# Equal destinations of a graph layer: a running sum over edges in order, in place of a mask product

## What was changed

While the first node phase runs, the edges of each tile are put in order of destination: a rank per edge (how many keys are smaller), a permutation mask of the ranks, and three bf16 products with it per tile, for the columns of edge numbers and for the rows of destinations. From the ordered rows a carry is made that is 1 where an edge has the destination of the one before it. In the edge phase a scan along the columns of h_pre then adds up equal destinations before the product with Wl, and the mask product, with the split of its operand, is dropped. The last edge of a destination, which holds the sum, goes to the node's row. The lookups of the counts use two bf16 products for a float32 one and four regions of two banks. The product of an edge tile goes round four banks and not two.

```diff
             def edge_product(l, t):
...
-                if e >= 2:
-                    pe.wait_ge(e_p_low, e - 1)
-                psum, rows = bank[4 + t % 2][0:EDGE_ROWS, :], slice(i * EDGE_ROWS, (i + 1) * EDGE_ROWS)
+                if t >= 4:
+                    pe.wait_ge(e_out, e - 3)
+                psum, rows = bank[4 + t % 4][0:EDGE_ROWS, :], slice(i * EDGE_ROWS, (i + 1) * EDGE_ROWS)
...
-            def edge_sum(l, t):
...
-                nc.tensor.matmul(psum, mask, p_low[0:EDGE_ROWS, t % 2, :], start=True, stop=False)
-                nc.tensor.matmul(psum, mask, p_high[0:EDGE_ROWS, t % 2, :], start=False, stop=True
-                                 ).then_inc(e_summed, 1)
...
+            def h_sum_of(l, g, m):
+
+                h = l * EDGE_TILES + g * GROUP + m
+                dve.wait_ge(e_h_pre, h + 1)
+                if h == 0:
+                    dve.wait_ge(carry_done, EDGE_TILES)
+                V.tensor_tensor_scan(h_pre[:, m % 2, :],
+                                     carry[:, g * GROUP:(g + 1) * GROUP, :].rearrange("p t e -> p (t e)"),
+                                     h_pre[:, m % 2, :], 0.0, ALU.mult, ALU.add).then_inc(e_h_sum, 1)
...
             def h_high_of(l, g, m):
-                act.wait_ge(e_h_pre, l * EDGE_TILES + g * GROUP + m + 1)
+                act.wait_ge(e_h_sum, l * EDGE_TILES + g * GROUP + m + 1)
...
             def edge_out(l, t):
                 e, slot = l * EDGE_TILES + t, t % OUT_RING
-                act.wait_ge(e_summed, e + 1)
+                act.wait_ge(e_product, e + 1)
...
+            def sort(t):
+
+                pe.wait_ge(perm_done, t + 1)
+                pe.wait_ge(number_b_done, t + 1)
+                if t == 0:
+                    pe.wait_ge(values_done, 4)
+                if t >= 1:
+                    pe.wait_ge(row_sorted, t)
+                order = perm[0:EDGE_ROWS, t % SORT_RING, :]
+                nc.tensor.matmul(bank[3][0:EDGE_ROWS, P + 4 * t:P + 4 * t + 4], order, values[0:EDGE_ROWS, t, :],
+                                 start=True, stop=True)
+                for a in range(2):
+                    last = nc.tensor.matmul(bank[3][:, 0:EDGE_ROWS], number_b[0:EDGE_ROWS, t % PLACE_RING, a, :],
+                                            order, start=(a == 0), stop=(a == 1))
+                last.then_inc(tile_sorted, 1)
...
             def lookup(t):
...
-                nc.tensor.matmul(bank[2 + t % 2][0:EDGE_ROWS, 0:P], reached[:, t % STEP_RING, :], count_steps[:],
-                                 start=True, stop=True).then_inc(looked_up, 1)
+                    pe.wait_ge(into_ready, 1)
+
+                step, q = t // LOOKUPS, t % LOOKUPS
+                if step >= 2:
+                    pe.wait_ge(count_read, (step - 1) * LOOKUPS)
+                for a in range(2):
+                    last = nc.tensor.matmul(bank[2 + step % 2][0:EDGE_ROWS, q * P:(q + 1) * P], reached[:, t % STEP_RING, :],
+                                            steps_b[:, a, :], start=(a == 0), stop=(a == 1))
+                last.then_inc(looked_up, 1)
...
+            def number_b_of(t):
...
+                for a in range(2):
+                    last = S.activation(number_b[0:EDGE_ROWS, t % PLACE_RING, a, :], ones[0:EDGE_ROWS, :],
+                                        ACT.Identity, scale=number[0:EDGE_ROWS, a, t:t + 1])
+                last.then_inc(number_b_done, 1)
+
+            def sorted_row(t):
+                act.wait_ge(tile_sorted, t + 1)
+                S.activation(dst_row[:, t, :], bank[3][:, 0:EDGE_ROWS], ACT.Identity).then_inc(row_sorted, 1)
...
+            def carry_of(t):
+
+                dve.wait_ge(row_sorted, t + 1)
+                V.tensor_tensor(carry[:, t, 1:EDGE_ROWS], dst_row[:, t, 1:EDGE_ROWS], dst_row[:, t, 0:EDGE_ROWS - 1],
+                                ALU.is_equal).then_inc(carry_done, 1)
...
                 for s in range(EDGE_TILES):
                     g, i = s // GROUP, s % GROUP
...
                     if g + 1 < GROUPS:
                         h_pre_of(l, g + 1, i)
-                    mask(l, s)
-                    if g + 1 < GROUPS:
+                        h_sum_of(l, g + 1, i)
                         h_low_of(l, g + 1, i)
-                    p_low_of(l, s)
```

More of the change, by code:

```diff
@@ L15 @@
 DMA = 16
-CONSTS = 7
+CONSTS = 8
 IN_RING = 8
@@ L23 @@
 HOT_RING = 4
+SORT_RING = 4
+PLACE_RING = 3
 STEP_RING = 4
@@ L47 @@
 STEP_RANK = 2
-STEP_PLACES = 43
-STEP_LOOKUP = 46
+STEP_SORT = 4
+STEP_SORTED = 45
+STEP_LOOKUP = 48
 LOOKUPS = 2
-STEP_SHARE = 70
+STEP_SHARE = 71
 def sage_kernel(nc, x_in, src_cols, dst_cols, dst_rows, weights, out):
@@ L100, in sage_kernel @@
         ident = sb("ident", [P, P], F32)
-        below = sb("below", [P, P], F32)
+        after = sb("after", [P, P], F32)
         column_no = sb("column_no", [P, P], F32)
@@ L116, in sage_kernel @@
         lo_f = sb("lo_f", [P, EDGE_TILES], F32)
-        earlier = sb("earlier", [P, EDGE_TILES], F32)
+        key_f = sb("key_f", [P, EDGE_TILES], F32)
+        place = sb("place", [P, EDGE_TILES], F32)
+        number = sb("number", [P, 2, EDGE_TILES], F32)
+        values = sb("values", [P, EDGE_TILES, 4], BF16)
+        in_order = sb("in_order", [P, EDGE_TILES, 4], F32)
+        sorted_src_f = sb("sorted_src_f", [P, EDGE_TILES], F32)
+        sorted_src = sb("sorted_src", [P, EDGE_TILES], I32)
+        sorted_number = sb("sorted_number", [P, EDGE_TILES], F32)
+        sorted_lo = sb("sorted_lo", [P, EDGE_TILES], F32)
+        continues = sb("continues", [P, EDGE_TILES], F32)
         to_spare = sb("to_spare", [P, EDGE_TILES], F32)
@@ L139, in sage_kernel @@
         rows_out = sb("rows_out", [P, OUT_RING, D], F32)
+        spare = [residual[:, i // 4, (i % 4) * P:(i % 4 + 1) * P] for i in range(9)]
+        rows_i = spare[0][0:EDGE_TILES, 0:EDGE_ROWS].bitcast(I32)
+        rows_f = spare[1][0:EDGE_TILES, 0:EDGE_ROWS]
+        row_keys = spare[2][0:EDGE_TILES, 0:EDGE_ROWS]
+        counts, count_steps, steps_lo_f = spare[3:6]
+        steps_i = [spare[i].bitcast(I32) for i in (6, 7)]
+        steps_b = spare[8].bitcast(BF16).rearrange("p (a c) -> p a c", a=2)
         xt_high = [sb(f"xt_high{i}", [P, K * GROUP_ROWS], F32R) for i in range(2)]
@@ L144, in sage_kernel @@
         h_pre = sb("h_pre", [P, 2, GROUP_ROWS], F32)
+        early = h_pre[:].rearrange("p a c -> p (a c)").bitcast(BF16)
+        nb_words, perm_words, reach_words = PLACE_RING * 2 * P, SORT_RING * EDGE_ROWS, STEP_RING * EDGE_ROWS
+        assert nb_words + perm_words + reach_words <= 4 * GROUP_ROWS
+        number_b = early[:, 0:nb_words].rearrange("p (r a c) -> p r a c", r=PLACE_RING, a=2)
+        perm = early[:, nb_words:nb_words + perm_words].rearrange("p (r c) -> p r c", r=SORT_RING)
+        reached = early[:, nb_words + perm_words:nb_words + perm_words + reach_words].rearrange(
+            "p (r c) -> p r c", r=STEP_RING)
         h_high = sb("h_high", [P, 2, K, GROUP_ROWS], F32R)
         h_low = sb("h_low", [P, 2, K, GROUP_ROWS], F32R)
-        p_high = sb("p_high", [P, 2, D], F32R)
-        p_low = sb("p_low", [P, 2, D], F32R)
         stats = sb("stats", [P, IN_RING, 6], F32)
@@ L176, in sage_kernel @@
         row_loaded = sems("row_loaded", ROW_CHUNKS)
-        row_ranked = sem("row_ranked")
-        into_steps = sem("into_steps")
+        keys_done = sem("keys_done")
+        values_done = sem("values_done")
+        placed = sem("placed")
+        perm_done = sem("perm_done")
+        number_b_done = sem("number_b_done")
+        tile_sorted = sem("tile_sorted")
+        row_sorted = sem("row_sorted")
+        carry_done = sem("carry_done")
+        order_steps = sem("order_steps")
+        number_done = sem("number_done")
+        next_product = sem("next_product")
+        src_ready = sem("src_ready")
         into_ready = sem("into_ready")
@@ L393, in _ @@
             triangle(ident, ALU.is_equal)
-            triangle(below, ALU.is_gt, -1)
             G.memset(dst_i[:], PAD_NODE).then_inc(pads_done, 1)
             G.memset(src_i[:], 0).then_inc(pads_done, 1)
-            G.memset(earlier[:], 1.0).then_inc(pads_done, 1)
+            G.memset(continues[:], 1.0).then_inc(pads_done, 1)
+            G.memset(in_order[:], 0.0).then_inc(pads_done, 1)
+            G.memset(carry[:], 0.0).then_inc(pads_done, 1)
             G.iota(column_no[:], pattern=[[1, P]], base=0, channel_multiplier=0,
@@ L406, in _ @@
                             pattern=[[1, P]], channel_multiplier=-1).then_inc(next_done, 1)
+            G.affine_select(out=after[:], in_=ones[:], compare_op=ALU.is_equal, fill=0.0, base=1,
+                            pattern=[[1, P]], channel_multiplier=-1).then_inc(consts, 1)
             G.memset(rows_out[:, 0, :], 0.0).then_inc(spare_cleared, 1)
@@ L437, in _, with count_masks @@
             pool.wait_ge(consts, CONSTS)
-            pool.wait_ge(digits, 6)
-            for t in range(EDGE_TILES):
+            def count_masks(t):
```

(160 more changed lines are left out.)

56 lines of the change are left out of this document (20 added, 36 removed).

## The computation

```python
def _sage_conv(x, src, dst, Wp, bp, Wl, bl, Wr):
    h = jax.nn.relu(x @ Wp.T + bp)
    agg = jax.ops.segment_sum(h[src], dst, num_segments=N)
    cnt = jax.ops.segment_sum(jnp.ones((src.shape[0],), x.dtype), dst, num_segments=N)
    agg = agg / jnp.maximum(cnt, 1.0)[:, None]
    return agg @ Wl.T + bl + x @ Wr.T
```

## Where the time went without the edit

| what | value |
|---|---|
| time, median of 3 runs | 1701.73 us (1700.76 to 1707.29) |
| the profiled execution, its time | 1701.59 us |
| its span in the profile | 1699.7 us |
| TensorE busy (matmul) | 1586.3 us, 93% |
| VectorE busy | 918.5 us, 54% |
| ScalarE busy | 755.2 us, 44% |
| GpSimd busy | 502.3 us, 30% |
| granted TensorE clock, mean | 0.974 |
| chain that ended last | PE 85%, DMA 7%, DVE 3%, ACT 2%, issue 2% |

### One profiled run, no edit

How to read it: one execution, slowest core, us unless ns; L and a number is a source line. 1 busy time by engine, 2 the same in 40 slices (tenths; PEclk the granted TensorE clock), 3 DMA queues, 4 the chain that set the end, 5 groups by cost and what they waited for, 6 DMA issues and landing times.

```text
span 1699.7 us, 22083 instructions
## 1 busy us (share of the span) xinstructions
PE 1586.3 (93%) x7594; PEld 1285.0 (76%) x7594; DVE 918.5 (54%) x2233; ACT 755.2 (44%) x1386; POOL 502.3 (30%) x468
## 2 busy tenths in 40 slices
PE   6999989899999399999989999949999998999994
PEld 4777778788888278888878888837888887888883
DVE  6777665445444166766544544416666664444441
ACT  4555333233333275766523433327676652333331
POOL 3432221243422200100034433223353444343222
PEclk9999999999999799999999999988999999999997
DMA  9777554444433477777545443349999984444433
GB/s 332 274 244 242 190 182 172 121 90 87 78 53 44 101 265 240 246 245 247 188 140 108 81 87 54 41 77 346 312 337 326 330 278 149 74 81 81 63 43 44
DMA packets 148086, 284.42 MB, mean 167 GB/s; under 512 B 18281, under 2 KB 18281, under 8 KB 147977
## 3 DMA queue, kind: packets, MB, share of 16 engines
q1 hardware_dynamic: 121096, 220.09, 37.9%
q0 software_dynamic: 26880, 62.93, 20.9%
HBM read 126.69 MB, written 156.26 MB: 166 GB/s over the span
## 4 chain that ended last, share of the span: by engine, by line
PE 85%; DMA 7%; DVE 3%; ACT 2%; issue 2%; SPq 0%; POOL 0%; POOLq 0%; ACTq 0%
PE bank L512 12%; PE bank L513 12%; PE bank L514 12%; PE bank L579 6%; PE bank L580 6%; PE bank L581 6%; PE bank L498 6%; PE bank L600 6%; PE bank L598 6%; PE bank L599 6%; DMA node_z<-rows_out,into_i 4%; PE bank L564 3%; PE bank L610 1%; PE bank L611 1%; DMA out<-rows_out,into_i 1%
## 5 line engine op out<-in xcount | busy, mean ns | idle before, releaser
L512 PE MATMUL bank<-w_high_r,xt_low 128*128 128x512 f32 x948 | 396.2, 418 | 0.0
L513 PE MATMUL bank<-w_low_r,xt_high 128*128 128x512 f32 x948 | 375.8, 396 | 0.0
L514 PE MATMUL bank<-w_high_r,xt_high 128*128 128x512 f32 x948 | 375.5, 396 | 0.0
L715 ACT ACTIVATE h_high<-h_pre 128x500 fp32r<-128x500 f32 x120 | 74.6, 622 | 334.0 <-DVE h_pre L921 334.0
L431 POOL DMA_INDIRECT node_z<-rows_out,into_i x80 | 126.0, 1575 | 321.2 <-ACT rows_out L735 260.0
L514 PEld LDWEIGHTS bank<-w_high_r,xt_high 128*128 128x128 f32 x948 | 179.4, 189 | 42.7
L498 PE MATMUL bank<-ident,xn 128*128 128x128 f32 x948 | 146.7, 279 | 67.5 <-ACT xn L697 61.4
L579 PE MATMUL bank<-xt_low,w_high_p 128*128 128x500 f32 x480 | 197.8, 412 | 9.9 <-DVE xt_low L913 6.6
L513 PEld LDWEIGHTS bank<-w_low_r,xt_high 128*128 128x128 f32 x948 | 180.4, 190 | 31.8
L512 PEld LDWEIGHTS bank<-w_high_r,xt_low 128*128 128x128 f32 x948 | 180.0, 190 | 32.0
L794 DVE TENSOR_TENSOR xt_low<-bank,xt_high 128x512 fp32r<-128x512 f32 x158 | 109.3, 692 | 165.4 <-ACT xt_high L677 164.8
(11 more groups left out here) (93 smaller groups left out, 2232.5 us busy)
## 6 DMA issues: line engine op xcount, KB each, us to landing
node_x<-xn SPq DMA_DIRECT2D x237, 256.0 KB, 2.7
node_z<-rows_out SPq DMA_DIRECT2D x159, 256.0 KB, 2.0
rows_in<-node_z SPq DMA_DIRECT2D x158, 256.0 KB, 4.1
out<-rows_out SPq DMA_DIRECT2D x80, 256.0 KB, 3.3
rows_in<-x SPq DMA_DIRECT2D x78, 256.0 KB, 2.9
residual<-x SPq DMA_DIRECT2D x78, 256.0 KB, 4.1
stage<-Wr_t SPq DMA_DIRECT2D x12, 256.0 KB, 4.0
stage<-Wp_t SPq DMA_DIRECT2D x3, 1024.0 KB, 7.7
```

The source lines that it names most:

```text
L512: nc.tensor.matmul(psum, low[:, k, :], w_high["r"][:, k, :], start=(k == 0), stop=False)
L513: nc.tensor.matmul(psum, high[:, k, :], w_low["r"][:, k, :], start=False, stop=False)
L514: last = nc.tensor.matmul(psum, high[:, k, :], w_high["r"][:, k, :], start=False, stop=(k == K - 1))
```

## Timing with the edit

Run time went down by 3.5%.

| | before | after |
|---|---|---|
| time, median | 1702.08 us (1700.76 to 1707.29, 4 runs) | 1643.45 us (1637.18 to 1648.0, 4 runs) |
| the profiled execution, its time | 1701.59 us | 1648.0 us |
| its span in the profile | 1699.7 us | 1646.1 us |
| granted TensorE clock, mean | 0.974 | 0.965 |

The ratio is 0.9647, with a 95% interval from 0.9608 to 0.9687: the kernel is 58.6 us faster. The execution profiled after the change is the slowest of its four, so the differences of the two traces add up to 53.6 us.

A forecast was written before the change was run, and what follows sets the result against it. TensorE was taken to set the edge phase's pace, with scatter-adds as second limit. From 1701.7 us, 60 off for edge phases, 9 added for the scan and 2 for the first node phase gave 1653 us, between 1640 and 1671.

The forecast's parts named there:

- two matmuls of 512 columns on each edge tile: Edge phase: dropping the mask products saves TensorE 0.47 us a tile on about 33 of 40 tiles, 15.5 us a layer.
- The second limit: Edge phase: scatter-adds, each waiting for the one before, need about 5.5 us a tile, still under the expected 5.95 us.
- The earlier output: Last edge tiles of each layer: the output no longer waits for the sum, an estimated 3 to 6 us gained.
- The scan at the start of the edge phase: A 1.2 us VectorE pass, on the path for four blocks: 3 us a layer lost, 9 us in all; hidden inside the loop.
- The first node phase: Added ordering work against faster lookups, taken to nearly cancel; 2 us of loss in the sum.
- the ordering: First node phase: three small matmuls a step over 40 steps cost 8 to 12 us, longer start and VectorE bursts about 4.
- the faster lookups: First node phase: bf16 in place of four fp32 matmuls (0.72 us of a 4.39 us step) gives back 8 to 15 us.
- The strongest way to a slower end: First node phase: five-engine handshake around one single-buffered sort bank stretches 40 steps by 1.5 us each, giving about 1713 us.

## Review

### Why the prediction was right

The forecast was 1653 us, between 1640 and 1671 us, and faster with a chance of 0.91. Measured were 1643.45 us, 58.6 us less than before.

**The main cause: TensorE no longer spends two matmuls of 512 columns on each edge tile.** TensorE stood back to back in the edge phase, and a step went from 6.42 to 5.94 us. With two matmuls put back into the changed kernel the step was 6.42 us again and the kernel took 1690.91 us: 47.5 us more. The two matmuls are thus most of the gain of 58.6 us. The forecast had 15.5 us a layer, 46.5 us.

**The second limit was seen in the right place.** The forecast held that a scatter-add every 5.5 us (4.8 us to land, 0.69 us of issue) would still fit under the shorter step. It did, for the step was 5.94 us, and both numbers of the scatter-add are unchanged after.

**The earlier output: right.** The output of a tile had waited for the sum, which stood behind the next tile's product. The forecast gave 3 to 6 us a layer and took about 4.5 us. With the output held back by one product in the changed kernel it took 1656.49 us: 13.0 us, 4.3 us a layer. The kernel before with mask, split and sum left out, and the output taken straight from the product, took 1639.2 us, 63.2 us less, which agrees with the two parts, 47.5 + 13.0 = 60.5 us.

**The scan at the start of the edge phase: right in kind, a little small.** The forecast took 1.2 us for the scan, and 1.20 us was measured, where the subtraction over the same 128x500 took 0.68 us. That the figure was met exactly is partly luck: it was worked out as half the rate of a pass of 0.74 us, and that would be 1.48 us. The Trainium skill, "DVE: opcode table, instruction layouts, handler registers and perf-mode slots", section "Datapath and trigger behaviour", says that the scan feeds a result back to an earlier stage and runs at half throughput. The trace is near that: 1.20 us is 1.8 times 0.68 us. Inside the loop the scan costs nothing that the step shows: the kernel without mask, sum and scan has a step of 5.94 us too. At the start of the edge phase it costs: a block of the projection takes VectorE, with one pass of ScalarE that it waits for, 3.84 us there, and TensorE 3.15 us, so TensorE waited up to 3.12 us and then ran at a granted clock of 0.50, the lower of its two levels (1.2 GHz for 2.4 GHz), for some 4 us (matmuls 0.42 us apart, not 0.23). With the scan left out of the first group of each layer the kernel took 1632.06 us, 11.4 us less; the forecast had 9 us, with no term for the clock.

**The first node phase: the step that failed.** The forecast let the ordering and the faster lookups "nearly cancel", with 2 us to the bad. In the traces that phase became 10.9 us shorter. The ordering was sized too high: a step with it took 3.45 us where it had taken 3.31 us, and with the longer start that came to about 6.4 us, not 12 to 16 us. The lookups were sized by the wrong thing: by their float32 products, 0.72 us a step, for 8 to 15 us. They gave back 17.3 us, and nearly all of it was a wait. TensorE had waited for VectorE, which works in order and reads a lookup only after the output of the node product. With bf16 kept and only one lookup to a bank again, each waiting for the reading of the last but one, a step went from 3.46 to 4.25 us and the kernel took 1658.4 us, 15.0 us more. Four regions in two banks let the reading lag a step further behind, and the wait is gone. The forecast did not see this wait.

The parts together: 47.5 + 13.0 + 17.3 - 11.4 - 6.4 = 60.0 us, against 58.6 us measured. That they agree to 1.4 us is partly luck, as runs of one of these kernels lie up to 11 us apart. The two traces alone say much the same: the three edge phases, from the last node output of a layer to the first of the next or the end, became 47.5 us shorter (two matmuls and earlier output less the scan), the first node phase 10.9 us shorter, and the other two node phases 4.8 us longer, which makes up the 53.6 us between these two executions. So the forecast was 9.6 us too high mainly by the first node phase, for which it had 2 us of loss in place of 10.9 us of gain. The strongest way to a slower end, a handshake of five engines that stretches 40 node steps by 1.5 us each, did not come about: the stretch was 0.14 us a step.

### What to carry to other kernels

Where one engine runs back to back, move work from it to an engine with idle time, even at a higher price there (two matmuls cost 0.48 us of the step, the scan 1.20 us), and then look at the start of the stage, where that engine has no lead yet. Ask of a producer in order how far its consumer may lag: a second region per bank was worth more here than cheaper products. And when transfers take over the end of a stage, count from when the first of them can start, not only how long each takes.

### What the runs showed of the hardware

Runs of one kernel differ: the four of the changed kernel lie within 10.8 us (1637.18 to 1648.0 us), the 18 of the kernel before within 8.5 us (1698.77 to 1707.29 us). Part of it lies where TensorE multiplies by one column in the second and third node phase (32 matmuls that fold the offset into the bias). In the second layer of the kernel after they stand here (start us, us):

```profile
619.26 4.68 PE L626 MATMUL bank<-shift,stage 128*128 128x1 f32 x32
```

Windows around that place (length, busy of each engine, granted clock, DMA share, GB/s):

```profile
610.00:622.00 12.00, 12.00 (x70) 10.31 (x68) 6.86 (x19) 6.35 (x12) 0.00 (x0) 0.98 0.76 257
622.00:630.00 8.00, 8.00 (x32) 6.95 (x32) 2.31 (x7) 2.30 (x5) 0.00 (x0) 0.60 0.28 96
630.00:640.00 10.00, 10.00 (x52) 8.17 (x51) 6.44 (x18) 6.67 (x14) 0.00 (x0) 1.00 0.74 235
```

The granted clock was 0.60 in the middle stretch, which begins among the one-column matmuls, and 1.00 behind it. In the kernel before the stretch at the same place (651 to 659 us) had 0.79. The change does not touch this code. The two node steps around these matmuls took 8.26 + 4.89 us in the second layer of the kernel after, and 6.75 + 3.23 us, at a granted clock of 1.00, in the changed kernel with one lookup to a bank, which has the same code there. The kernel before without the sum has the longer first step (8.07 us) in the second layer and 6.75 us in the third. So it differs from execution to execution and is not shown to be a cost of the change. In the two traces it accounts for some 5 us to the bad of the changed kernel (the node phases of the second and third layer took 1.6 and 3.2 us more from first to last output).
